# Group scales by a pairwise maximum, row powers on GpSimd, and a new order around the second projection, in a fused attention and feed-forward layer

### What does this kernel compute?

```python
def ternary_quant(w_fp32, g=64):                       # feed-forward weights
    w = w_fp32.astype(jnp.bfloat16)
    w_g = w.reshape(-1, g)
    scale = jnp.clip(jnp.mean(jnp.abs(w_g), axis=-1, keepdims=True), 1e-08, None)
    q = jnp.clip(jnp.round(w_g / scale), -1, 1)
    w_hat = (q * scale).reshape(w.shape)
    return w + jax.lax.stop_gradient(w_hat - w)

def attn(x, W_qkv, W_out):                             # x: (4, 1024, 512), 16 heads of 32
    q, k, v = jnp.split(x @ W_qkv.T, 3, axis=-1)       # then to (b, h, l, 32)
    q, k = elu(q) + 1.0, elu(k) + 1.0
    out = q * jnp.cumsum(k * v, axis=2) / (q * jnp.cumsum(k, axis=2) + 1e-9)
    return merge_heads(out) @ W_out.T * 32 ** (-0.5)

def ffn(x, w_gate_up, w_proj):                         # (4096, 512) and (512, 2048)
    gate, up = jnp.split(x @ ternary_quant(w_gate_up).T, 2, axis=-1)
    h = silu(gate) * up
    return rms_norm(h) @ ternary_quant(w_proj).T

x = x + layernorm(attn(layernorm(x), W_qkv, W_out))
x = x + layernorm(ffn(layernorm(x), w_gate_up, w_proj))
```

### What does the change do?

- The scale of a group was `max(sum / 64, 1e-8)` by a tensor_scalar. Now the sums stay undivided: `grs` gets a second column preset to 64e-8, and a tensor_reduce takes the maximum of each pair. Scales are 64 times larger, and the rounding constants, the clip bounds and `UNIT` are changed to match.
- The power of two of a row came from two scalar_tensor_tensor operations on VectorE. It now comes from three operations on GpSimd (`row_power`); the product of two maxima before it becomes a tensor_reduce on VectorE, and the reciprocal after it stays on VectorE (`row_shrink`).
- The lists of the engines are reordered in the start phase: the first scales stand among the attention tiles, the output projection of the second attention stands behind the first pair of feed-forward units, the last attention tile of the third chunk stands ahead of two other steps on VectorE, and `add_final(0)` comes one tile earlier.
- In the attention of the third chunk TensorE runs groups 0 to 5 before the first projection of the second chunk, then 6 and later 2 projection tiles between groups, and the last 8 after group 11. The waits of `out_hi` and `back_lo` are by single tiles to match.

The diff, with most unchanged lines cut:

```diff
 EPS_RMS = 2.0 ** -23
-ROUND = 1.5 * 2.0 ** 23
+GROUP = 64
+ROUND = 1.5 * 2.0 ** 23 / GROUP
 SCALE3 = 256.0
-UNIT = 2.0 ** -12
+UNIT = 2.0 ** -12 * GROUP ** 2
 SCALE_H = SCALE3 * UNIT
 LEADING_BIT = 2.0 ** 23 + 1.0
-GROUP = 64
 HEADS = 16
...
         gsc = sb("gsc", [P, RING, QG], BF16)
-        grs = sb("grs", [P, RING, QG], F32)
+        grs = sb("grs", [P, RING, QG, 2], F32)
...
         q_bound = sem("q_bound")
+        q_power = sem("q_power")
         q_shrink = sem("q_shrink")
...
             sp.dma_start(x1[:], x_ch[0]).then_inc(xres_loaded, 16)
-            load_halves(RAW, 12)
+            load_halves(RAW, 15)
             sp.wait_ge(att_hi, 2 * KD)
...
             sp.dma_start(x1_b[:], x_ch[1]).then_inc(xres_loaded, 16)
-            load_halves(12, 22)
+            load_halves(15, 22)
             sp.wait_ge(x1_ready, 2 * NT)
...
                 transpose_x1(0, lambda k: None)
-                pe.wait_ge(att_hi, 2 * KD)
-                pe.wait_ge(att_lo, 2 * KD)
-                for t in range(NT):
-                    wait_group_read(pe, 1, 8 + t)
-                    project_att(1, t, ps[4 + t])
...
                     transpose_half(TURNED[m][0], 1)
+                    if m == 0:
+                        pe.wait_ge(att_hi, 2 * KD)
+                        pe.wait_ge(att_lo, 2 * KD)
+                        for t in range(NT):
+                            wait_group_read(pe, 1, 8 + t)
+                            project_att(1, t, ps[4 + t])
                 pe.wait_ge(ln2_x, 2 * NT)
...
                 square_sums(1)
-                pe.wait_ge(FF_SECOND["silu_done"], MT)
-                pe.wait_ge(FF_SECOND["h_done"], MT)
-                for k in range(KD):
-                    wait_hid(1, k)
-                    for t in range(NT - 1):
-                        project_tile(1, k, t)
-                pe.wait_ge(ss_read, 2)
-                for k in range(KD):
-                    project_tile(1, k, NT - 1).then_inc(FF_SECOND["pr_done"], 1)
-                for k in range(KD, MT // 2):
-                    project_second(k)
-                for g in range(3, NG):
+                for g in range(3, 6):
                     if g == 3:
...
                     group(2, g, start=True)
-                    if MT // 2 + g - 3 < MT:
-                        project_second(MT // 2 + g - 3)
+                pe.wait_ge(FF_SECOND["silu_done"], MT)
+                pe.wait_ge(FF_SECOND["h_done"], MT)
+                pe.wait_ge(ss_read, 2)
+                second = {6: range(0, 6), 9: range(6, 8)}
+                for g in range(6, NG):
+                    for k in second.get(g, ()):
+                        project_second(k)
+                    wait_group_read(pe, 2, g - 4)
+                    group(2, g, start=True)
+                for k in range(8, MT):
+                    project_second(k)
                 for k in range(KD):
...
-            pe.wait_ge(setup_done, 8)
+            pe.wait_ge(setup_done, 9)
             start()
...
             def out_hi(s, j):
...
                 act.wait_ge(att_out, at(KD, s, j))
-                if j == 0 and s == 2:
-                    act.wait_ge(FF_SECOND["pr_done"], MT // 2)
+                if s == 2:
+                    act.wait_ge(FF_SECOND["pr_done"], j + 1)
                 if j == 0 and s == 3:
...
                 cast(4), out_hi(1, 1), features(1, 3, True)
-                cast(5), out_hi(1, 2), x3_hi(0), out_hi(1, 3), turn(0), turn(1)
-                for b in (0, 1):
-                    put_half(b, 0), put_half(b, 1), turn_and_cast(b)
+                cast(5), turn(0), turn(1), out_hi(1, 2), x3_hi(0)
+                put_half(0, 0), put_half(0, 1), turn_and_cast(0), out_hi(1, 3)
+                put_half(1, 0), put_half(1, 1), turn_and_cast(1)
                 for m in range(BEHIND):
...
                 features(2, 0, True), features(2, 1, True), out_hi(2, 0), features(2, 2, True)
-                out_hi(2, 1), features(2, 3, True), out_hi(2, 2)
+                out_hi(2, 1), features(2, 3, True), out_hi(2, 2), out_hi(2, 3)
                 act.wait_ge(qkv_done, 3 * NG)
                 split_x(3, bank=lambda k: ps[4 + k])
-                out_hi(2, 3)
...
         def _(pool):
-            for n, (t, v) in enumerate(((ident_f, 0.0), (ident_b, 0.0), (unit_b, 0.0), (ones, 1.0), (mhalf, -0.5))):
+            for n, (t, v) in enumerate(((ident_f, 0.0), (ident_b, 0.0), (unit_b, 0.0), (ones, 1.0), (mhalf, -0.5), (grs, GROUP * 1e-8))):
                 pool.memset(t[:], v).then_inc(setup_done, 1)
-            pool.wait_ge(setup_done, 5)
+            pool.wait_ge(setup_done, 6)
             for t, v in ((ident_f, 1.0), (ident_b, 1.0), (unit_b, UNIT)):
...
                 for i in range(PARTS):
-                    pool.tensor_tensor(part(yq, i), part(wb, i), spread(grs[:, b % RING], i), ALU.mult).then_inc(q_y, 1)
+                    pool.tensor_tensor(part(yq, i), part(wb, i), spread(grs[:, b % RING, :, 0], i), ALU.mult).then_inc(q_y, 1)
+            def row_power(i):
+                pair = slice(2 * i, 2 * i + 2)
+                bound, power, rest = row_bound[:, pair], grow[:, pair], shrink[:, pair]
+                pool.wait_ge(q_bound, i + 1)
+                pool.tensor_scalar(power, bound, LEADING_BIT, None, ALU.mult).then_inc(q_power, 1)
+                pool.wait_ge(q_power, 2 * i + 1)
+                pool.tensor_tensor(rest, power, bound, ALU.subtract).then_inc(q_power, 1)
+                pool.wait_ge(q_power, 2 * i + 2)
+                pool.tensor_tensor(power, power, rest, ALU.subtract).then_inc(q_grow, 1)
...
                 if b + 4 < NBATCH:
-                    divide(b + 4)
+                    power_and_divide(b + 4)
+            def power_and_divide(b):
+                divide(b)
+                if BATCHES[b][0] == "gu" and BATCHES[b][1] % 2 == 1:
+                    row_power(BATCHES[b][1] // 2)
...
             def start():
                 norm_x(0), numden(0, 0), norm_x(1), numden(0, 1), numden(0, 2), numden(0, 3)
-                numden(1, 0), numden(1, 1), finish_x1(0), numden(1, 2), norm_x1(1), numden(1, 3)
-                divide(0), divide(1), scale_back(0), divide(2), scale_back(1), divide(3)
-                scale_back(2), divide(4), rstd("2", 1), scale_back(3), divide(5), finish_x1_rows(1, x1_b)
+                numden(1, 0), divide(0), numden(1, 1), rstd("2", 0), finish_x1_rows(0)
+                divide(1), row_power(0), scale_back(0), norm_x1(1), numden(1, 2), divide(2), scale_back(1)
+                numden(1, 3), divide(3), row_power(1), scale_back(2), divide(4), scale_back(3), divide(5)
                 for m in range(BEHIND):
                     b = TURNED[m][0]
+                    scale_back(b + 2)
+                    if m == 0:
+                        rstd("2", 1)
                     if m == 1:
+                        finish_x1_rows(1, x1_b)
+                    if m == 2:
                         norm_x1(2, x1_b)
-                    scale_back(b + 2), divide(b + 4), add_square(0, m)
+                    power_and_divide(b + 4), add_square(0, m)
                 for m in range(BEHIND, MT):
-                    b = TURNED[m][0]
-                    scale_back_and_divide(b)
-                    add_square(0, m)
+                    b, n = TURNED[m][0], m - BEHIND
+                    scale_back_and_divide(b), add_square(0, m)
                     if TURNED[m][-1] > b:
                         scale_back_and_divide(b + 1)
-                    add_square(1, m - BEHIND)
-                    if m == 11:
+                    if n > 0:
+                        add_square(1, n - 1)
+                    if m == MT - 1:
                         norm_x(2)
                 for m in range(MT - BEHIND, MT):
-                    if m == MT - 1:
+                    add_square(1, m - 1)
+                    if m == MT - 3:
                         rstd("f", 0)
-                    add_square(1, m)
+                add_square(1, MT - 1)
                 close(1, Step(1))
...
                     dve.wait_ge(q_wb, 2 * (b + 1))
-                    dve.tensor_reduce(grs[:, b % RING], PLACES[b][0][:].rearrange("p (g e) -> p g e", e=GROUP), AX_X, ALU.add,
+                    dve.tensor_reduce(grs[:, b % RING, :, 0], PLACES[b][0][:].rearrange("p (g e) -> p g e", e=GROUP), AX_X, ALU.add,
                                       apply_absolute_value=True).then_inc(q_sum, 1)
...
             def scale_rest(b):
...
                     return
-                sums, scales = grs[:, b % RING], gsc[:, b % RING]
+                scales = gsc[:, b % RING]
                 dve.wait_ge(q_sum, b + 1)
-                dve.tensor_scalar(scales, sums, 1.0 / GROUP, 1e-8, ALU.mult, ALU.max).then_inc(q_scale, 1)
+                dve.tensor_reduce(scales, grs[:, b % RING], AX_X, ALU.max).then_inc(q_scale, 1)
                 dve.wait_ge(q_scale, b + 1)
-                dve.reciprocal(sums, scales).then_inc(q_rec, 1)
```

(71 more changed lines are left out.)

### What did one profiled run look like?

The page is one execution under the profiler, slowest core; times in us unless marked ns, Lnnn a source line. Parts: engine busy times, 40 slices in busy tenths (PEclk is TensorE's granted clock), DMA queues, the critical chain, the costliest instruction groups (busy, mean ns, idle before and its releaser), DMA issues. The chain is left out here.

```text
span 1226.8 us, 14574 instructions
## 1 busy us (share of the span) xinstructions
PE 1113.3 (91%) x5376; PEld 663.5 (54%) x5376; DVE 817.2 (67%) x1240; ACT 441.8 (36%) x752; POOL 524.3 (43%) x468
## 2 busy tenths in 40 slices
PE   6996668878989969899999999999999999899997
PEld 5774434434546657345864477446844486454443
DVE  5999999998642577853786358744786378535423
ACT  4233245555531112443134323342334313333432
POOL 1536585768521335332443425442533244315322
PEclk9997788999999989999999999999999999999999
DMA  7020222210003021000210021000210020100000
GB/s 266 1 69 9 95 86 87 69 52 27 1 1 103 1 68 35 1 1 1 69 35 1 1 70 35 1 1 1 69 35 1 1 70 1 35 1 1 35 1 35
DMA packets 29078, 44.97 MB, mean 37 GB/s; under 512 B 1360, under 2 KB 9552, under 8 KB 29008
## 3 DMA queue, kind: packets, MB, share of 16 engines
q1 hardware_dynamic: 29008, 44.05, 11.0%
HBM read 34.60 MB, written 9.44 MB: 36 GB/s over the span
## 5 line engine op out<-in xcount | busy, mean ns | idle before, releaser
L522 PE MATMUL bank<-x3t,wgu_t 128*128 128x512 f16 x1536 | 353.8, 383 | 12.8 <-ACT ht L941 9.0
L522 PEld LDWEIGHTS bank<-x3t,wgu_t 128*128 128x128 bf16 x1536 | 149.2, 99 | 196.4 <-ACT ht L941 13.9
L1160 POOL TENSOR_TENSOR acc<-acc,ht 128x512 f32<-128x512 f32 x105 | 137.1, 1306 | 272.3 <-ACT ht L975 272.1
L558 PE MATMUL bank<-wproj_t,hid 128*128 128x512 bf16 x896 | 211.1, 381 | 5.2 <-DVE x3t_b L1412 5.2
L1425 DVE TENSOR_TENSOR ht<-ht,bank 128x512 f32<-128x512 f32 x112 | 76.1, 679 | 158.5 <-PE bank L522 126.9
L503 PE MATMUL bank<-xnt,wqkv_hi 128*128 128x512 f32 x672 | 171.6, 398 | 9.0 <-DVE x L1450 4.1
L503 PEld LDWEIGHTS bank<-xnt,wqkv_hi 128*128 128x128 f32 x672 | 127.0, 190 | 37.1 <-issue 8.9
L558 PEld LDWEIGHTS bank<-wproj_t,hid 128*128 128x128 f16 x896 | 87.7, 98 | 109.1 <-issue 6.8
L965 ACT ACTIVATE hid<-ht 128x512 f16<-128x512 f32 x112 | 70.5, 630 | 198.8 <-DVE ht L1425 198.7
L1431 DVE TENSOR_TENSOR hid<-ht,hid 128x512 f16<-128x512 f32 x112 | 95.0, 848 | 60.8 <-ACT hid L965 60.5
L1108 POOL TENSOR_TENSOR tk<-tq,ts 128x512 f32<-128x512 f32 x28 | 58.2, 2077 | 145.3 <-DVE ts L1355 145.3
(11 more groups left out here) (159 smaller groups left out, 1559.0 us busy)
## 6 DMA issues: line engine op xcount, KB each, us to landing
raw_q<-in_L_ffn_w_gate_up_dram SPq DMA_DIRECT2D x32, 256.0 KB, 2.8
xn<-in_L_attn_x_dram SPq DMA_DIRECT2D x7, 1024.0 KB, 5.3
out_dram<-xn SPq DMA_DIRECT2D x7, 1024.0 KB, 8.7
x<-in_L_attn_x_dram SPq DMA_DIRECT2D x6, 1024.0 KB, 6.4
raw_q<-in_L_ffn_w_proj_dram SPq DMA_DIRECT2D x16, 256.0 KB, 3.0
raw_a<-in_L_attn_W_qkv_dram SPq DMA_DIRECT2D x4, 768.0 KB, 9.1
xn<-in_L_attn_x_dram SPq DMA_DIRECT2D x4, 256.0 KB, 3.2
raw_out<-in_L_attn_W_out_dram SPq DMA_DIRECT2D x1, 1024.0 KB, 12.7
```

Source lines behind the costliest of these rows:

```text
L522: last = pe.matmul(bank[:], wgu_t[:, k, first_row:first_row + P], x[:, part, k], start=(n == 0), stop=(n == 2 * KD - 1))
L558: last = pe.matmul(bank[:], hid_of(f, part, k)[:, t * P:(t + 1) * P], wproj_t[:, k], start=(k == 0 and part == 0), stop=(k == MT - 1 and p ...
L1160: pool.tensor_tensor(acc[:], acc[:], ht_of(f)[:, m % 2], ALU.add).then_inc(q["acc_done"], 1)
```

### How long did it take before?

| | |
|---|---|
| time, median of 3 | 1227.97 us (1226.73 to 1228.46) |
| the profiled execution's own time | 1228.56 us |
| its span in the trace | 1226.8 us |
| TensorE matmuls (PE) busy | 1113.3 us, 91% |
| VectorE (DVE) busy | 817.2 us, 67% |
| ScalarE (ACT) busy | 441.8 us, 36% |
| GpSimd (POOL) busy | 524.3 us, 43% |

### What was expected?

The prediction took VectorE as the bound between 140 and 310 us, and TensorE behind the third chunk's attention. It summed 1228 - 18 (weight loop) - 8 (third chunk's attention) = 1202 us, range 1190 to 1218.

### What happened to the run time?

Change in run time: -0.82%.

The changed kernel takes 1217.08 us (median of 4, 1216.35 to 1217.54); the kernel before 1227.79 us in the same comparison. The ratio is 0.9918, 95% interval 0.9903 to 0.9932: 10.7 us faster, where 26 us were forecast. The profiled execution of the changed kernel took 1217.17 us, with a span of 1215.1 us.

What follows compares the result with a forecast made beforehand.

Steps and rivals of the forecast that it cites:

- Step 1: Weight loop, 140 to 310 us: VectorE is the bound, busy 159.5 of 170 us; cheaper operations take 26.8 us off it.
- Step 2: Same stretch: TensorE, with 38.8 us idle, can follow, but other VectorE operations wait more; 18 us come back.
- Step 3: While first weights are made: the moved attention projection gives TensorE work, but VectorE sets the pace; adds nothing.
- way to the other side: GpSimd waits move whole onto VectorE's remaining operations, and it stands at row powers and late low parts: about 1234 us.
- Step 4: Third chunk's attention: eight projections behind group 11 and the earlier final sum cover TensorE waits of 10.3 us; 8 counted.

### Why was the prediction wrong?

The direction was right and the size was not: 26 us were forecast, 18 from cheaper operations in the weight loop and 8 from the third chunk's attention, and 10.7 us came (1217.1 us). The main cause is a part of the change that the sum had at zero: the new order of the hand-over from attention to the weight loop. In it the first weights are made among the last attention tiles, and the output projection of the second attention stands behind the first pair of feed-forward units. With this hand-over put back and all else as changed, the kernel took 1205.0 us, so it costs 12.1 us.

The other two parts are the new order around the second projection, worth 13.4 us alone on the kernel before (1214.3 us), and the cheaper operations with the loop's new lists, worth 9.3 us on top of that (1214.3 to 1205.0). 1227.7 - 13.4 - 9.3 + 12.1 = 1217.1. The shares depend somewhat on the order in which the parts are taken: taking the projection's order out of the changed kernel costs 15.6 us. Against the sum, the hand-over is 12.1 us worse, the operations are 8.7 us worse (9.3 for 18) and the attention is 5.4 us better (13.4 for 8). That the time still lies just inside the range of 1190 to 1218 us is luck: the third error made up for part of the first two.

**Step 1, VectorE bounds the stretch from 140 to 310 us, and 26.8 us leave it.** The first half held: VectorE was busy 159.5 of 170 us. The second held only for the rows of the removed operations, and the pairwise maximum took 186 ns instead of the 110 ns assumed. Taking them away does not take away what made them long. In the loop between the fifth and sixteenth hidden tile of the first chunk, with the old hand-over in both kernels, the two scalar_tensor_tensors and the scale's cheaper operation freed 7.0 + 4.8 + 8.9 - 2.6 = 18.1 us. The subtraction of the weights and the two low parts of the hidden values, which stayed, grew from 51.8 to 63.2 us with the same counts (16, 11 and 11), by 11.4 us. VectorE's busy time fell by 6.6 us only. Their rows, before (200 to 332 us; the seventeenth subtraction takes 0.7 us) and with the cheaper operations (198 to 319 us):

```profile
L1290 DVE TENSOR_TENSOR yq<-yq,wb 128x1024 bf16<-128x1024 bf16 x17 | 26.5, 1557 | 2.5 <-POOL yq L1083 2.5
...
L1431 DVE TENSOR_TENSOR hid_b<-ht_b,hid_b 128x512 f16<-128x512 f32 x11 | 14.2, 1291 | 0.7 <-ACT hid_b L965 0.7
L1431 DVE TENSOR_TENSOR hid<-ht,hid 128x512 f16<-128x512 f32 x11 | 11.8, 1071 | 0.2
```

```profile
L1305 DVE TENSOR_TENSOR yq<-yq,wb 128x1024 bf16<-128x1024 bf16 x16 | 30.4, 1900 | 0.9 <-POOL yq L1092 0.9
...
L1448 DVE TENSOR_TENSOR hid_b<-ht_b,hid_b 128x512 f16<-128x512 f32 x11 | 16.7, 1516 | 3.5 <-ACT hid_b L964 3.5
L1448 DVE TENSOR_TENSOR hid<-ht,hid 128x512 f16<-128x512 f32 x11 | 16.1, 1459 | 0.1
```

The timeline shows how. Here is the kernel before:

```profile
218.19 0.25 DVE L1254 RECIPROCAL grs<-gsc 128x16 f32<-128x16 bf16 x1
...
218.52 1.92 POOL L1076 TENSOR_TENSOR yq<-wb,grs 128x1024 bf16<-128x1024 bf16 x1 [1.00 <-DVE grs L1254]
...
218.70 1.75 DVE L1268 SCALAR_TENSOR_TENSOR shrink<-row_bound 128x2 f32<-128x2 f32 x1
```

and here the changed kernel with its old hand-over:

```profile
221.77 0.25 DVE L1270 RECIPROCAL grs<-gsc 128x16 f32<-128x16 bf16 x1
...
221.96 0.69 DVE L1442 TENSOR_TENSOR ht_b<-ht_b,bank 128x512 f32<-128x512 f32 x1
...
222.25 1.91 POOL L1074 TENSOR_TENSOR yq<-wb,grs 128x1024 bf16<-128x1024 bf16 x1
...
222.56 2.15 DVE L1305 TENSOR_TENSOR yq<-yq,wb 128x1024 bf16<-128x1024 bf16 x1
```

VectorE's reciprocal releases GpSimd's multiplication of 1.9 us. The next VectorE operation that reads two operands from SBUF starts during it and ends behind it: before, the operation on 128x2 (218.70 to 220.45, GpSimd until 220.44), after, the subtraction (2.15 us, 0.69 where GpSimd is idle). All 8 of these operations on 128x2 in the kernel before started 0.2 us after such a multiplication and ended 0.02 us after its end. The product with a PSUM bank in between starts ahead of GpSimd and takes its usual 0.69 us. The wait belongs to GpSimd's operation, and whoever comes next pays it. Two inputs are not needed for it: the old scale's tensor_scalar, with one tensor as input, took 0.17 us alone and up to 0.85 us when it started in a GpSimd multiplication, ending with it.

The Trainium skill, page "SBUF — State Buffer", section "Who interferes with whom", says that a VectorE instruction with two SBUF inputs contends with a GpSimd instruction that reads SBUF, and that tensor_reduce on trn2 never does. The rows agree: a tensor_reduce on 128x1024 took 1.21 us before and after, whatever GpSimd did. With the two scalar_tensor_tensors put back on VectorE its busy time over the whole kernel was 805.7 us against 805.2 without them.

**Step 2, of the 26.8 us 18 come back in time.** Measured 9.3 us, the loop's new lists included, so the term was twice too large. The prediction kept back 9 us for moved waits and for a TensorE with little slack; in the loop alone 11.4 of 18.1 us turned up again as waits of other VectorE operations. That TensorE would be left little slack was right in part: it is busy 112.7 of 121 us in the loop. But it was not the limit. With the subtraction left out as well the loop took 114 us and the kernel 1192.2 us, 12.8 us less for a row of 41.5 us. Relief of VectorE is paid at about a third here: 9.3 us for 29.1 us of rows in the whole start phase (14.0 + 6.4 + 13.2 less 4.5; 26.8 is the count for 140 to 310 us), 5.3 for the 16.5 us of the two scalar_tensor_tensors alone, 12.8 for 38 (the subtraction's 41.5 less the 3.6 us of its stand-in). How the other 4 us of the 9.3 divide between the scale's tensor_reduce and the loop's new lists was not tried.

**Step 3, the moved attention projection fills TensorE while the first weights are made, and the new hand-over adds nothing, as VectorE sets the pace there.** This is the step that failed most. VectorE did set the pace (68.8 busy of 71 us), so a new list that makes it stand costs time. And the old order already had the projection where TensorE waits. The timelines of TensorE, before and changed:

```profile
128.11 2.04 PE L616 MATMUL bank<-wout_hi,outt_b 128*128 128x512 f32 x4 [9.16 <-issue]
```

```profile
142.23 0.26 PE L493 MATMUL bank<-ident_b,wb 128*128 128x128 bf16 x1 [19.14 <-DVE x3t L1435]
...
158.23 1.17 PE L617 MATMUL bank<-wout_hi,outt_b 128*128 128x512 f32 x4
```

In the old order TensorE did the attention projection of the second chunk from 128 to 142 us, while VectorE made the first weights, and began to turn those at 141.9 us, right behind it. In the new order it stood from 123 to 142 us, began to turn the first weights at 142.2 us, no earlier, and the projection came at 158 to 169 us, when its place was wanted for feed-forward tiles. Over 100 to 140 us its granted clock fell from 0.70 to 0.60 (windows of the kernel before, then of the changed one: us, busy of PE, PEld, DVE, ACT, POOL, clock, DMA share, GB/s):

```profile
100.00:140.00 40.00, 22.72 (x85) 17.78 (x84) 38.67 (x58) 7.84 (x15) 23.67 (x19) 0.70 0.14 46
```

```profile
100.00:140.00 40.00, 9.21 (x38) 6.79 (x36) 29.08 (x50) 7.00 (x14) 24.32 (x26) 0.60 0.04 13
```

During the late projection VectorE stood 11.1 us and GpSimd 14.7 us, since the first hidden value may be stored only when the projection is through: its buffer lies on the projection's input. The timelines of VectorE and GpSimd in the changed kernel:

```profile
158.39 0.69 DVE L1311 TENSOR_TENSOR yq<-yq,wb 128x1024 bf16<-128x1024 bf16 x1
170.13 0.69 DVE L1454 TENSOR_TENSOR hid<-ht,hid 128x512 f16<-128x512 f32 x1 [11.05 <-ACT hid L965]
```

```profile
155.06 1.91 POOL L1075 TENSOR_TENSOR yq<-wb,grs 128x1024 bf16<-128x1024 bf16 x1
171.70 1.90 POOL L1093 TENSOR_TENSOR yq<-yq,gsc 128x1024 bf16<-128x1024 bf16 x1 [14.73 <-DVE yq L1303]
```

With this projection moved, together with its statistics, its final steps and the order of the weight loads, the kernel took 1211.5 us, 6.6 us more than in the old order. The other 5.5 us belong to the rest of the new lists, in which VectorE stands in line behind GpSimd work that was put ahead: 3.2 us for a row power that waits behind a divide, 5.2 and 2.0 us for the denominators of the last attention tiles, 3.9 us for a store by ScalarE. Which of these counts how much was not tried one by one. The prediction named VectorE standing at GpSimd's row powers and at the late low parts only as its way to the other side, together with the moved waits; both happened, and neither alone was enough to make the kernel slower.

**Step 4, in the third chunk's attention 8 of 10.3 us come back.** The mechanism was right and the term too small: 13.4 us on the kernel before, 15.6 us as the loss when it is put back in the changed kernel. Of the two waits that were named, the 6.2 us for the last group's read went whole and the 4.1 us for the final sum of the first chunk became 2.8 us with this part alone and 2.2 us in the changed kernel, so about 8 us is what they gave. The sum had left out the rest. Two smaller waits shrank by 2.6 us (3.4 us ahead of the fourth chunk's first groups, of which 1.4 went, and 1.2 us ahead of the projection). And TensorE with fewer holes is granted 0.98 of its clock instead of 0.92 from the first group to the attention projection, with 72.7 us busy instead of 76.6 for the same work. Behind the wait of 4.1 us the first eight matmuls of that attention took 3.24 us; eight like them, four us later, took 1.98.

### What carries over to other kernels?

Where a tiny VectorE operation takes two microseconds, ask which GpSimd instruction it stands behind, and which VectorE operation comes next: if that one also reads two operands from SBUF, or is a tensor_scalar, removing the first moves the wait and saves little. Do not take a fall of VectorE's busy time for relief: the new hand-over took 14 us off it and made the kernel 12.1 us slower. Before moving a block of matmuls out of a stretch where TensorE waits anyway, look at what it was filling and at what waits for its result; here one filler block moved behind the first tiles, with what follows from it, cost 6.6 us. Reorder one hand-over at a time: of three parts one gained 13.4 us, one 9.3, and one lost 12.1, and the total hid all three.

### What did the runs show of the hardware?

- A scalar_tensor_tensor on 128x2 takes 160 ns with GpSimd idle and 1.75 us when it starts right behind the start of one of its multiplications (8 of 8 in the kernel before); a tensor_scalar on 128x16 takes 170 ns alone and up to 850 ns beside them. A tensor_reduce of 128x32 to 128x16 took 186 ns on average over all 24 cases, and one of 128x16 to 128x2 111 ns, the same in every kernel.
- The busy time of an engine can stay the same (805.7 and 805.2 us) when 16 us of its rows are removed, because the rows contain waits for another engine.
- TensorE's granted clock was 0.60 over 40 us in which it was busy for 9.2 us, 0.70 where it was busy for 22.7 of them, and 0.99 to 1.00 in the loop with 93 to 95% busy.
